# The band mask of a windowed attention laid by sixteen 32x32 bf16 products in place of four full ones, in an eight-core Trainium2 kernel

## The chip, the cores and the metric

The kernel runs on the 8 cores of one Trainium2 chip (two dies of four cores). Each core computes two of the 16 sequences with its own copy of the program, and no core waits for another. The metric is device time in microseconds, that of the slowest core. Times were taken for three runs. One more execution was profiled, and the profile's page is that of its slowest core, core 1.

## The reference, cut to what matters

Four layers work on x of shape (16, 128, 128): a cross attention with a state space convolution, a mixture of experts, a second cross attention, and last a stack of six blocks (`DEPTH = 6`), each a windowed self-attention followed by a gated feed-forward network. The change lies in that stack. Its attention has 16 heads of 64 and windows of 32 tokens, and a token sees its own window up to itself and part of the one before:

```
n, HEADS, DIM_HEAD, WINDOW = 128, 16, 64, 32      # n tokens of one sequence here
for i in range(DEPTH):
    q, k, v = split(shift_tokens(x) @ Wqkv[i])
    q, k = rotary(l2norm(q) * q_scale[i]), rotary(l2norm(k) * k_scale[i])
    sim = q @ k.T * 8.0                             # per head; i, j are tokens
    sim = where((i < j) | (i > j + WINDOW) | outside_the_two_windows, -max, sim)
    x = softmax(sim) @ v @ Wo[i] + x
    xn = layernorm(shift_tokens(x))
    a, gate = split(xn @ W1[i] + b1[i])
    x = (a * gelu(gate)) @ W2[i] + b2[i] + x
```

The kernel takes the scores of a head as one 128x128 matrix (128 queries by 128 keys) and adds a 128x128 band, which is zero where a key is seen and very negative elsewhere.

## The kernel before, in words

The program is written engine by engine: TensorE (`pe`), VectorE (`dve`), ScalarE (`act`), GpSimd (`pool`) and SyncE (`sp`) each have one list of steps in an order written out by hand, and they are held together by counting semaphores (`done[...]`). There is no scheduler. After a prologue, which holds the first three layers and ends at about 168 us, the last layer is a software pipeline over 12 *units*: unit n is sequence n % 2 in block n // 2. In one pass of the loop `for h in range(3, UNITS + 3)` TensorE works on three units at once: `late` (outputs, projection and feed-forward), `old` (spreading of the norms, values, scores) and `mid` (rows of q and k, sums of squares).

TensorE's order in one pass is: probs_turned(late, 3), outputs(late, 0), outputs(late, 1), projected, shifted, norms_spread(old), values(old), normed_turned(late), gate_up(late), **scores(old)**, linear_up(late), and then what ends the pass.

`scores(n)` fills the four PSUM banks of the tile pAB, one for each group of four heads, 128 partitions (queries) by 512 columns (four heads by 128 keys). First the band is laid with `start=True`: the bf16 identity as weights, and as the moving operand the band, which the tile `band_sb` holds four times side by side, 512 columns (L961). Then 32 fp32 products add q times k (L967), each on 32 of the array's 128 rows: the heads' features lie in row group g = partitions 32g to 32g+31, and that group writes bank g. L967 shows as 64 matmul records a unit, since an fp32 product is recorded twice, and a bf16 product once.

After scores, VectorE's maxima (L1636, tile nm) and ScalarE's exponentials (L1280) read pAB; `values_out` (L1242) is ScalarE's copy of the values, and xsT (L1268) the turned input of the next rows. The probabilities are scaled by GpSimd (L645), turned by TensorE (L1044) and copied to probT by ScalarE (L1288). `outputs(n, j)` (L1056) multiplies the values with eight heads' probabilities: it waits for the copies p(2j) and p(2j+1) of groups 2j and 2j+1, and for kmA or kmB, VectorE's products with the rotary tables (L1576). ScalarE makes the four copies in the order 0, 2, 1, 3. In the last unit (n = 11) two of these copies are made by VectorE instead.

Other lines that the text names: gate_up is L947 and linear_up L953, both 128x128 fp32 products; L1065 is the projection; L1614 is VectorE's norming of the keys (kn); L1021 sums squares with weights of 32 columns; L926 and L1035 are products at the end of the prologue, L926 with weights of 32 columns.

Shapes in the rows read as rows*columns of the weights, then partitions x columns of the moving operand.

Of the kernel before, what the change touches and what calls it, by code (L numbers as in the profile page):

```python
# [31 lines left out]
T = 128  # L32
# [41 lines left out]
UNITS = B * DEPTH  # L74
# [102 lines left out]
def flamingo(nc, a, out):  # L177

    with ExitStack() as ctx:
        def sb(name, shape, dt=F32):  # L180
            return ctx.enter_context(nc.sbuf_tensor(name, shape, dt))

        def sem(name):
            return ctx.enter_context(nc.semaphore(name))
# [10 lines left out]
        identb = sb("identb_sb", [128, 128], BF16)  # L195


        band = sb("band_sb", [128, 4, 128], BF16)
# [22 lines left out]
        LC = sb("LC", [128, DEPTH, L_ALL])  # L221
        B2 = sb("B2", [128, DEPTH, D])
        shift = sb("shift_sb", [128, 128])
        band0 = sb("band_f32", [128, 128])


        sq = part(4, 4 * T)
# [115 lines left out]
        def blocks(p):  # L343
# [3 lines left out]
        ld_setup, ld_first, ld_rows, ldc = sem("setup_constants_loaded"), sem("first_constants_loaded"), sem("row_constants_loaded"), sem("constants_loaded")  # L347
# [24 lines left out]
        done = {name: sem(name) for name in (  # L372
            "xsT", "kA", "kB", "qA", "qB", "ksqA", "ksqB", "qsqA", "qsqB", "kmA", "kmB", "qmA", "qmB", "kaddA", "kaddB", "qaddA", "qaddB", "ss",
# [29 lines left out]
        def group(g):  # L403

            return (pA, pB)[g // 2][:, g % 2, :]
# [88 lines left out]
        @block.sync  # L494
        def _(sp):
            sp.dma_start(R0[:, 0:R0_SETUP], a["r0"][0:R0_SETUP].partition_broadcast(128)).then_inc(ld_setup, 16)
            sp.dma_start(W0[:, 0:W0_SETUP], a["w0"][:, 0:W0_SETUP]).then_inc(ld_setup, 16)
            sp.dma_start(CO[:], a["cols"]).then_inc(ld_setup, 16)
            sp.dma_start(X[:], a["x"].rearrange("b t d -> t b d")).then_inc(s_x, 16)
            sp.dma_start(vm8[:], a["vmask"]).then_inc(ld_first, 16)  # L500
            sp.dma_start(ident[:], a["ident"]).then_inc(ld_first, 16)
            sp.dma_start(CX[:], a["ctx"].rearrange("p (b s) -> p b s", b=B)).then_inc(ld_first, 16)
            sp.dma_start(W0[:, W0_SETUP:W0_FIRST], a["w0"][:, W0_SETUP:W0_FIRST]).then_inc(ld_first, 16)
            sp.dma_start(tm8[:], a["tmask"]).then_inc(ld_first, 16)
            sp.dma_start(R0[:, R0_SETUP:], a["r0"][R0_SETUP:].partition_broadcast(128)).then_inc(ld_rows, 16)
            sp.dma_start(W0[:, W0_FIRST:W0_FILM], a["w0"][:, W0_FIRST:W0_FILM]).then_inc(ld_film, 16)
            sp.dma_start(W0[:, W0_FILM:], a["w0"][:, W0_FILM:]).then_inc(ldc, 16)
            sp.dma_start(shift[:], a["shift"]).then_inc(ldc, 16)
            sp.dma_start(band0[:], a["band"]).then_inc(ldc, 16)
            sp.dma_start(rope[:], a["rope"].rearrange("p (x k t) -> p x k t", x=2, k=3)).then_inc(ldc, 16)  # L510
            sp.dma_start(heads_sum[:], a["heads_sum"].rearrange("p (x m) -> p x m", x=2)).then_inc(ldc, 16)
            sp.dma_start(key_heads[:], a["key_heads"].rearrange("p (c m) -> p c m", c=4)).then_inc(ldc, 16)
            sp.dma_start(query_heads[:], a["query_heads"].rearrange("p (c m) -> p c m", c=4)).then_inc(ldc, 16)
            sp.dma_start(LC[:], a["l1_cols"].rearrange("p (l c) -> p l c", l=DEPTH)).then_inc(ldc, 16)
            sp.dma_start(B2[:], a["l1_b2"].partition_broadcast(128).rearrange("p (l d) -> p l d", l=DEPTH)).then_inc(ldc, 16)
            sp.dma_start(b2m[:], a["b2m"]).then_inc(ldc, 16)
            sp.dma_start(MW1[:], a["mw1"].rearrange("p (e f) -> p e f", e=NE)).then_inc(s_mw, 16)
            sp.dma_start(MW2[:], a["mw2"].rearrange("p (e c d) -> p e c d", e=NE, c=4)).then_inc(s_mw, 16)
            sp.dma_start(WL[:, 0, :], a["w_l1"][0]).then_inc(s_w[0], 16)
            sp.wait_ge(P4y.sem, P4y.at("y7", B - 1))  # L520
            sp.dma_start(WL[:, 1, :], a["w_l1"][1]).then_inc(s_w[1], 16)
            for l in range(2, DEPTH):
                sp.wait_ge(done["z"], (l - 2) * B + B)
                sp.dma_start(WL[:, l % 2, :], a["w_l1"][l]).then_inc(s_w[l % 2], 16)
            for b in range(B):
                sp.wait_ge(done["x"], UNITS - B + b + 1)
                sp.dma_start(out.rearrange("b t d -> t b d")[:, b:b + 1, :], X[:, b:b + 1, :]).then_inc(s_out, 16)
            sp.wait_ge(s_out, 16 * B)
            for l in range(2):
                sp.wait_ge(s_w[l], 16 * (DEPTH // 2))  # L530
# [211 lines left out]
        def _(pe):  # L742
# [213 lines left out]
            def scores(n):  # L956

                pe.wait_ge(V5o.sem, V5o.at("x_out", B - 1))
                pe.wait_ge(done["kn"], n + 1)
                for g in range(4):  # L960
                    pe.matmul(group(g), identb[:], band[:].rearrange("p a b -> p (a b)"), start=True, stop=False, skip_group_check=True)  # L961
                r = turns_of[n % 2].rearrange("p a (c t) -> p a c t", t=T)
                for c in range(4):
                    for half in range(2):
                        for g in range(4):
                            at = slice(32 * g, 32 * g + 32)
                            ins = pe.matmul(group(g)[:, 128 * c:128 * c + 128], r[at, 1 + half, c, :], r[at, 5 + half, c, :], start=False, stop=(c == 3 and half == 1),  # L967
                                            tile_position=(32 * g, 0), skip_group_check=True)
                ins.then_inc(done["S"], 1)
# [77 lines left out]
            def outputs(n, j):  # L1047

                if n == UNITS - 1:
                    array_kept_busy_last(f"outputs {j}")  # L1050
                pe.wait_ge(done[f"p{2 * j}"], n + 1)
                pe.wait_ge(done[f"p{2 * j + 1}"], n + 1)
                pe.wait_ge(done["km" + "BA"[j]], min(n + 2, UNITS))
                for h in range(8 * j, 8 * j + 8):
                    o, at = E * (h % 2), T * (h % 8 // 2)
                    ins = pe.matmul(bank[f"O{j}"][o:o + E, at:at + T], v[:, n % 2, E * h:E * h + E], probT[:, h, :], start=True, stop=True)  # L1056
                ins.then_inc(done[f"O{j}"], 1)
# [129 lines left out]
            x1_outputs(1)  # L1187
            x1_projected(1)
            scores(0)
            next_turned(1)  # L1190
            rows_of(1, 0, 0)
# [376 lines left out]
        def _(dve):  # L1568
# [112 lines left out]
            def ran(name, ins):  # L1681

                ins.then_inc(SV.sem, SV.step(name))
                dve.wait_ge(SV.sem, SV.at(name, 0))
# [193 lines left out]
            def bands():  # L1878

                dve.wait_ge(ldc, 16 * N_CONST)  # L1880
                ran("identb", dve.tensor_copy(identb[:], ident[:]))
                ran("band", dve.tensor_copy(band[:], band0[:].unsqueeze(1).to_broadcast([128, 4, 128])))

            def conv(b):

# [330 lines left out]
def constants():  # L2216

    i, j = np.arange(T)[:, None], np.arange(T)[None, :]
    band = np.where((j <= i) & (j >= i - WINDOW), 0.0, BIG16).astype(np.float32)
    of_row = np.arange(128)[:, None] // EH  # L2220
    sums = np.zeros((128, 2, 32), np.float32)
    for x in range(2):
        sums[:, x, 4 * x:4 * x + 4] = of_row == np.arange(4)[None, :]
    spread = np.zeros((4, 32, 4, 4, EH), np.float32)
    spread_q = np.zeros((4, 32, 4, 4, EH), np.float32)
    for c in range(4):
        for i in range(4):
            spread[c, 4 + i, c, i] = 1
            spread_q[c, i, c, i] = 1
    return {  # L2230
        "ident": np.eye(128, dtype=np.float32),
        "heads_sum": sums.reshape(128, 64), "key_heads": spread.reshape(128, 512), "query_heads": spread_q.reshape(128, 512),
        "band": band,
        "shift": np.eye(128, k=1, dtype=np.float32),
        "rope": rope_tables(),
    }
# [83 lines left out]
```

## Time and profile before

| | |
|---|---|
| time, three runs | 443.41 us median (442.44 to 443.8) |
| profiled execution | 443.89 us, of which the slowest core's span is 442.1 us |
| spans of the eight cores | 438.3 to 442.1 us |
| TensorE busy | 358.3 us, 81% of the span |
| VectorE, ScalarE, GpSimd busy | 279.3, 263.3 and 176.9 us |
| L961 (band), 48 products | 12.3 us busy |
| L967 (scores), 768 records | 24.8 us busy |

A span runs from a core's first instruction to its last; the time of an execution has 1.8 us more around it. A matmul's duration in the profile is its latency with the pipeline's fill and drain, so matmuls that follow each other overlap in the rows, and the step between their starts is what one costs in a stream. Semaphore waits are not counted as busy.

### The profile page before, as it was taken

To read this page: it belongs to the slowest core of one execution; us is meant where nothing else is said; L and a number is where in the kernel's file an instruction comes from. 1 tells how busy PE (TensorE), PEld (TensorE's weight loads), DVE (VectorE), ACT (ScalarE), POOL (GpSimd) and SP (SyncE) were. 2 spreads that over 40 slices of the span, in tenths; PEclk is the share of its full clock that TensorE was granted. 3 is DMA by queue.
4 is the path that set the end of the run, shared out by engine and by line. 5 is a ranking of instruction groups with operands and counts; after the bars stand their busy time and mean duration, and the time that the engine had idled before them with its cause. 6 is when DMAs were issued, how large, how long until landed. Compare 5 with 4: busy or idle time off the path is not lost.

```text
span 442.1 us, 9889 instructions; the slowest of 8 cores (438.3 to 442.1 us)
## 1 busy us (share of the span) xinstructions
PE 358.3 (81%) x3902; PEld 288.4 (65%) x3902; DVE 279.3 (63%) x739; ACT 263.3 (60%) x819; POOL 176.9 (40%) x187
## 2 busy tenths in 40 slices
PE   0041886779888696999999999999999999999987
PEld 0020755569768475868686868686868686868686
DVE  0697759454463765767676767575757575757562
ACT  5932212137683424767686868595959595959572
POOL 0009101224016071686382727272735353534400
PEclk9999999589999978999999999999999999999999
DMA  6998000000000600000060006000600060000000
GB/s 136 281 323 305 7 0 1 1 0 1 1 1 2 243 2 1 1 1 4 1 245 1 1 1 246 2 1 1 245 1 2 2 245 2 1 1 1 1 7 7
DMA packets 4322, 25.78 MB, mean 58 GB/s; under 512 B 971, under 2 KB 2228, under 8 KB 3252
## 3 DMA queue, kind: packets, MB, share of 16 engines
q1 hardware_dynamic: 4276, 25.14, 17.1%
q8 instruction: 31, 0.51, 0.5%
q14 instruction: 15, 0.12, 0.1%
HBM read 25.01 MB, written 0.13 MB: 57 GB/s over the span
## 4 chain that ended last, share of the span: by engine, by line
PE 43%; ACT 19%; DVE 7%; issue 2%; POOLq 0%; POOL 0%; ACTq 0%
ACT arena L1280 13%; PE pD L1056 6%; PE pAB L967 6%; PE pD L1065 5%; PE pC L1012 5%; PE pC L1021 4%; ACT arena L1274 3%; PE pD L947 3%; PE pAB L961 2%; DVE nm L1636 2%; PE pAB L1044 2%; PE pAB L1033 2%; ACT xnT L1248 1%; PE pC L1006 1%; PE pAB L885 1%
## 5 line engine op out<-in xcount | busy, mean ns | idle before, releaser
L645 POOL TENSOR_TENSOR arena<-arena,rsum 128x512 f32<-128x512 f32 x44 | 45.7, 1040 | 98.5 <-DVE rsum L1650 98.5
L1280 ACT ACTIVATE arena<-pAB,nm 128x128 f32<-128x128 f32 x192 | 68.4, 394 | 14.9 <-DVE nm L1636 14.9
L639 POOL TENSOR_TENSOR arena<-arena 128x512 f32<-128x512 f32 x48 | 60.0, 1270 | 19.2 <-DVE arena L1576 19.2
L1636 DVE TENSOR_REDUCE nm<-pAB 128x4 f32<-128x512 f32 x48 | 31.5, 680 | 38.4 <-PE pAB L967 38.4
L1280 ACT ACTIVATION_READ_ACCUMULATOR arena<-pAB,nm 128x1 f32 x192 | 44.8, 233 | 0.0
L1242 ACT COPY arena<-pC 128x512 f32<-128x512 f32 x24 | 13.9, 578 | 35.9 <-PE pC L1012 35.9
L1576 DVE TENSOR_TENSOR arena<-pC,tables 128x1024 f32<-128x1024 f32 x26 | 30.6, 1220 | 5.2 <-ACT arena L1274 5.2
L747 PE MATMUL pAB<-ident_sb,XD 128*128 128x128 f32 x2 | 0.9, 448 | 37.0 <-DVE XD L174 37.0
L1576 DVE TENSOR_TENSOR arena<-pD,tables 128x1024 f32<-128x1024 f32 x22 | 25.9, 1220 | 4.6 <-ACT arena L1274 4.6
L1006 PE MATMUL pC<-xsT,WL 128*128 128x128 f32 x208 | 26.6, 283 | 1.5 <-ACT xsT L1268 1.5
L1044 PE MATMUL pAB<-ident_sb,arena 128*128 128x128 f32 x192 | 27.6, 276 | 0.2
L1288 ACT COPY arena<-pAB 128x512 f32<-128x512 f32 x46 | 26.0, 677 | 2.9 <-PE pAB L1044 2.0
L1006 PEld LDWEIGHTS pC<-xsT,WL 128*128 128x128 f32 x208 | 25.3, 198 | 2.3 <-ACT xsT L1268 1.2
L967 PEld LDWEIGHTS pAB<-arena 32*128 32x128 f32 x768 | 22.5, 187 | 5.1 <-issue 5.1
L1425 ACT ACTIVATE arena<-pD,CO 128x128 f32<-128x128 f32 x64 | 18.1, 367 | 12.6 <-PE pD L877 9.9
L1056 PE MATMUL pD<-arena 128*64 128x128 f32 x384 | 24.7, 277 | 0.5
L747 PEld LDWEIGHTS pAB<-ident_sb,XD 128*128 128x128 f32 x2 | 0.4, 183 | 37.8 <-issue 37.8
L1012 PE MATMUL pC<-WL,xsT 128*128 128x512 f32 x48 | 24.9, 639 | 0.0
L967 PE MATMUL pAB<-arena 32*128 32x128 f32 x768 | 24.8, 277 | 0.0
L1065 PE MATMUL pD<-WL,arena 128*128 128x128 f32 x192 | 24.6, 282 | 0.0
L1065 PEld LDWEIGHTS pD<-WL,arena 128*128 128x128 f32 x192 | 22.3, 192 | 2.1 <-issue 1.9
L1056 PEld LDWEIGHTS pD<-arena 128*64 128x64 f32 x384 | 21.1, 136 | 3.9 <-issue 2.7
(332 smaller groups left out, 891.9 us busy)
## 6 DMA issues: line engine op xcount, KB each, us to landing
WL<-w_l SPq DMA_DIRECT2D x6, 2624.0 KB, 11.1
arena<-mw SPq DMA_DIRECT2D x1, 2048.0 KB, 15.2
WL<-mw SPq DMA_DIRECT2D x1, 2048.0 KB, 19.6
W<-w SPq DMA_DIRECT2D x1, 972.0 KB
R<-r SPq DMA_DIRECT2D x1, 840.0 KB, 10.9
W<-w SPq DMA_DIRECT2D x1, 568.0 KB, 13.4
rope_sb<-rope SPq DMA_DIRECT2D x1, 384.0 KB
B<-l_b SPq DMA_DIRECT2D x1, 384.0 KB
```

What stands on the lines that cost most here:

```text
L639: pool.tensor_tensor(r[:, 4 * x + 1 + half, :], r[:, 4 * x + 1 + half, :], r[:, 4 * x + 3 * (1 - half), :], ALU.add).then_inc(done[f"{name ...
L645: pool.tensor_tensor(prob[:, in_group(g), :], prob[:, in_group(g), :], rsum[:, in_group(g)].unsqueeze(2).to_broadcast([T, 4, T]), ALU.mult ...
L967: ins = pe.matmul(group(g)[:, 128 * c:128 * c + 128], r[at, 1 + half, c, :], r[at, 5 + half, c, :], start=False, stop=(c == 3 and half == ...
L1006: ins = pe.matmul(rows(n, name)[:, 128 * c:128 * c + 128], weight(n, W_QKV + x * INNER + 512 * half + 128 * c, 128), xsT[:], start=True, s ...
L1012: pe.matmul(bank[f"v{j}"], xsT[:], weight(n, W_QKV + 2 * INNER + 512 * j, 512), start=True, stop=True).then_inc(done[f"v{j}"], 1)
L1044: ins = pe.transpose(group(g)[:, 128 * i:128 * i + 128], prob[:, 4 * g + i, :], ident[:])
L1056: ins = pe.matmul(bank[f"O{j}"][o:o + E, at:at + T], v[:, n % 2, E * h:E * h + E], probT[:, h, :], start=True, stop=True)
L1065: ins = pe.matmul(bank["y"], oT[:, c, :], weight(n, W_O + D * c, D), start=(c == 0), stop=(c == 7))
L1280: ins = act.activation(prob[:, h, :], group(g)[:, 128 * (h % 4):128 * (h % 4) + 128], ACT.Exp, bias=nm[:, h:h + 1], accum_out=psums[:, h:h ...
L1288: act.copy(probT[:, in_group(g), :], chunks(group(g))).then_inc(done[f"p{g}"], 1)
L1576: dve.tensor_tensor(out_, src, tab, ALU.mult).then_inc(done[f"{name}m{b}"], 1)
L1636: dve.tensor_reduce(nm[:, in_group(g)], chunks(group(g)), AX.X, ALU.max, negate=True).then_inc(done[f"neg{g}"], 1)
```

## The change

The band is laid by sixteen products of 32x32 weights instead of four of 128x128. Product (w, g) uses rows 32g to 32g+31 of the array and its columns 32w to 32w+31, writes partitions 32w to 32w+31 of bank g, and streams 512 columns: four times the same 128 columns of the band, through a step of zero, for queries 32w to 32w+31. So that each row group finds all four slices, the host sends the band regrouped as 128 x 4 x 128 fp32, the 32 rows of a slice repeated on four partition groups. The fp32 tile that receives it grows from 128 to 512 columns, and VectorE's copy to bf16 reads 512 columns without a broadcast.

In `outputs`, the wait for p(2j) stays only in the last unit. In the others TensorE waits for p(2j+1) and km alone.

```diff
-        band0 = sb("band_f32", [128, 128])
+        band0 = sb("band_f32", [128, 4, 128])
...
-            sp.dma_start(band0[:], a["band"]).then_inc(ldc, 16)
+            sp.dma_start(band0[:], a["band"].rearrange("p (w t) -> p w t", w=4)).then_inc(ldc, 16)
...
                 pe.wait_ge(V5o.sem, V5o.at("x_out", B - 1))
                 pe.wait_ge(done["kn"], n + 1)
-                for g in range(4):
-                    pe.matmul(group(g), identb[:], band[:].rearrange("p a b -> p (a b)"), start=True, stop=False, skip_group_check=True)
+                for w in range(4):
+                    for g in range(4):
+                        at = slice(32 * g, 32 * g + 32)
+                        pe.matmul(group(g)[32 * w:32 * w + 32, :], identb[at, at], band[at, w, :].unsqueeze(1).to_broadcast([32, 4, 128]), start=True, stop=False,
+                                  tile_position=(32 * g, 32 * w), skip_group_check=True)
...
                 if n == UNITS - 1:
                     array_kept_busy_last(f"outputs {j}")
-                pe.wait_ge(done[f"p{2 * j}"], n + 1)
+                if n == UNITS - 1:
+                    pe.wait_ge(done[f"p{2 * j}"], n + 1)
                 pe.wait_ge(done[f"p{2 * j + 1}"], n + 1)
...
-                ran("band", dve.tensor_copy(band[:], band0[:].unsqueeze(1).to_broadcast([128, 4, 128])))
+                ran("band", dve.tensor_copy(band[:], band0[:]))
...
-        "band": band,
+        "band": np.tile(band.reshape(4, 32, T).transpose(1, 0, 2).reshape(32, 4 * T), (4, 1)),
```

On TensorE, around scores in one pass of the loop, the kernel before has these rows (each with the semaphores that it waits for; here a shape is the moving operand's, and an fp32 product counts once):

```order
L1089 MATMUL pD<-ident_sb,xn 128x128 [waits xn]
L947 MATMUL pD<-xnT,WL 128x128 [waits xnTo]
L947 MATMUL pD<-xnT,WL 128x128 x2
L961 MATMUL pAB<-band_sb,identb_sb 128x512 [waits kn,x1_out_dve]
L961 MATMUL pAB<-band_sb,identb_sb 128x512 x3
L967 MATMUL pAB<-arena 128x128 x32
```

At the same place the changed kernel has these:

```order
L1093 MATMUL pD<-ident_sb,xn 128x128 [waits xn]
L947 MATMUL pD<-xnT,WL 128x128 [waits xnTo]
L947 MATMUL pD<-xnT,WL 128x128 x2
L963 MATMUL pAB<-band_sb,identb_sb 32x512 [waits kn,x1_out_dve]
L963 MATMUL pAB<-band_sb,identb_sb 32x512 x15
L970 MATMUL pAB<-arena 128x128 x32
```

Nothing moved past anything else: twelve more products of the same 512 columns stand between gate_up and the score products.

On TensorE, around outputs in one pass, the kernel before has these rows:

```order
L1044 MATMUL pAB<-ident_sb,arena 128x128 [waits pm3]
L1044 MATMUL pAB<-ident_sb,arena 128x128 x3
L1056 MATMUL pD<-arena 64x128 [waits kmB,p1,p0]
L1056 MATMUL pD<-arena 64x128 x7
L1056 MATMUL pD<-arena 64x128 [waits kmA,p3,p2]
L1056 MATMUL pD<-arena 64x128 x7
```

At the same place the changed kernel has these:

```order
L1047 MATMUL pAB<-ident_sb,arena 128x128 [waits pm3]
L1047 MATMUL pAB<-ident_sb,arena 128x128 x3
L1060 MATMUL pD<-arena 64x128 [waits kmB,p1]
L1060 MATMUL pD<-arena 64x128 x7
L1060 MATMUL pD<-arena 64x128 [waits kmA,p3]
L1060 MATMUL pD<-arena 64x128 x7
```

The order is the same, and each of the two first products has one wait less.

## Rows read from the trace of the kernel before

**Rows 1.** Spans and mean granted TensorE clock of cores and dies.
```profile
core 1: 442.1 us, clock 0.966
core 4: 438.3 us, clock 0.977
```

**Rows 2.** The page's chain that ended last, shares of the span by engine.
```profile
PE 43%; ACT 19%; DVE 7%; issue 2%; POOLq 0%; POOL 0%; ACTq 0%
```

**Rows 3.** Chain that ended last, in one unit: start us, us, what.
```profile
258.76 0.92 PE pAB L961 x4
...
261.72 0.02 issue
261.75 0.70 DVE nm L1636
```

**Rows 4.** Timeline of that unit: start us, us, what, count [idle before <-releaser].
```profile
257.22 1.29 DVE L1614 SCALAR_TENSOR_TENSOR arena<-pAB,arena 128x512 f32<-128x512 f32 x2 [0.33 <-POOL arena L639]
257.83 0.94 PE L947 MATMUL pD<-xnT,WL 128*128 128x128 f32 x6 [0.55 <-ACT xnT L1248]
258.63 0.56 PEld L961 LDWEIGHTS pAB<-band_sb,identb_sb 128*128 128x128 bf16 x4
258.66 1.02 PE L961 MATMUL pAB<-band_sb,identb_sb 128*128 128x512 bf16 x4
259.61 2.07 PE L967 MATMUL pAB<-arena 32*128 32x128 f32 x64
261.11 0.57 ACT L1242 COPY arena<-pC 128x512 f32<-128x512 f32 x1
```

**Rows 5.** TensorE's timeline in a window of 35 ns, 259.605 to 259.64 us.
```profile
259.61 0.39 PE L967 MATMUL pAB<-arena 32*128 32x128 f32 x4
```

**Rows 6.** Line L961, then L967: duration ns min/median/max, first and last start.
```profile
L961 PE MATMUL pAB<-band_sb,identb_sb x48: 376/378/390, 168.3 to 416.7; 128*128 128x512 bf16 x48
L967 PE MATMUL pAB<-arena x768: 269/270/373, 169.3 to 418.8; 32*128 32x128 f32 x192
```

**Rows 7.** TensorE's timeline at full width, 32 columns, and after scores.
```profile
164.11 1.06 PE L1035 MATMUL pC<-rnT,key_heads_sb 128*128 128x128 f32 x8
165.10 1.08 PE L926 MATMUL pAB<-arena 77*32 77x128 f32 x32
251.47 2.05 PE L1065 MATMUL pD<-WL,arena 128*128 128x128 f32 x16
261.61 0.94 PE L953 MATMUL pD<-xnT,WL 128*128 128x128 f32 x6
```

**Rows 8.** Waits of the whole trace: us in total, times, longest us.
```profile
DVE nm L1636 <- PE pAB L967: 38.4, 12, 3.6
ACT arena L1280 <- DVE nm L1636: 14.9, 13, 5.6
```

**Rows 9.** Timeline around outputs: ScalarE, VectorE and TensorE.
```profile
248.15 1.21 ACT L1288 COPY arena<-pAB 128x512 f32<-128x512 f32 x2
...
247.94 2.36 DVE L1576 TENSOR_TENSOR arena<-pD,tables 128x1024 f32<-128x1024 f32 x2 [0.41 <-ACT arena L1274]
...
249.46 2.08 PE L1056 MATMUL pD<-arena 128*64 128x128 f32 x32
```

**Rows 10.** TensorE's timeline, the band of the first unit.
```profile
168.33 1.04 PE L961 MATMUL pAB<-band_sb,identb_sb 128*128 128x512 bf16 x4 [1.28 <-DVE X L2033]
```

**Rows 11.** Stretches: us, busy us (count) of PE, PEld, DVE, ACT, POOL, clock, DMA.
```profile
175.00:178.50 3.50, 3.50 (x20) 3.50 (x20) 1.24 (x4) 3.07 (x15) 2.63 (x3) 0.57 0.00 0
200.00:420.00 220.00, 205.79 (x2505) 163.23 (x2503) 148.29 (x331) 159.96 (x505) 109.46 (x110) 1.00 0.14 51
```

**Rows 12.** GB/s in 40 slices; the band's transfer (KB), and its copy (ns).
```profile
GB/s 136 281 323 305 7 0 1 1 0 1 1 1 2 243 2 1 1 1 4 1 245 1 1 1 246 2 1 1 245 1 2 2 245 2 1 1 1 1 7 7
...
band_f<-band SPq DMA_DIRECT2D x1, 64.0 KB
...
L1882 DVE CAST band_sb<-band_f x1: 427/427/427, 71.2 to 71.2; 128x512 bf16<-128x512 f32 x1
```

## The prediction, made before the changed kernel ran

> **What bounds the kernel now.** I began with the spans of the cores: 438.3 to 442.1 us, one program, no core waiting for another [rows 1]. The time is that of one core's dependent chain, and I read core 1. The page's chain that ended last gives TensorE 43% of the span, ScalarE 19% and VectorE 7% [rows 2]: no engine is the bound alone, the work goes round between them. So the next view is that chain in order of time, in one unit. The reader is to see that the band stands on it, and that the first maximum of the scores follows TensorE with 0.02 us of issue between [rows 3]. What TensorE saves there, the maxima see at once, if they and the exponentials behind them are otherwise ready.
>
> They are. VectorE stood idle before the scores' maxima in all 12 units, 38.4 us in total, so 3.2 us a unit [rows 8]. ScalarE is nearer: its wait for the first maxima was 14.9 us over 13 times with a longest of 5.6 us, so (14.9 - 5.6) / 12 = 0.78 us in an ordinary unit [rows 8]. In the unit shown the cause is plain: the values' copy ends at 261.11 + 0.57 = 261.68 us, the maximum at 261.75 + 0.70 = 262.45 us [rows 3, 4]. That copy stands in ScalarE's order behind the gelus of gate_up, which is ahead of the band, so it does not come earlier. **0.78 us a unit is the most that can be won at this place**; beyond it the exponentials would wait for ScalarE itself.
>
> Can the chain go round past the scores? The rotary products, the sums of squares, GpSimd's scaling and the keys' norm all start from squares or sums that ScalarE makes after this unit's exponentials, so they come earlier with them. The keys of the next scores were ready at 257.22 + 1.29 = 258.51 us, just before TensorE came (first weights 258.63) [rows 4]; that is close, but they lie ahead of the band, as gate_up does, and both shift alike.
>
> **What the band costs now.** Four products take 1.02 us, the last one 0.378 us, so they start (1.02 - 0.378) / 3 = 0.214 us apart [rows 4, 6]: 512 columns at 2.4 GHz, the granted clock being 1.00 from 200 to 420 us [rows 11]. The first starts at 258.66, the last at 258.66 + 3 x 0.214 = 259.30, and the first score product at 259.61 [rows 4]. That is 0.31 us after the last band product, of which 0.214 is its stream; the other 0.095 us is the change from full tiles to 32-row ones. The way back costs the same: the scores' last record starts at 259.61 + 2.07 - 0.27 = 261.41, linear_up at 261.61 [rows 4, 6, 7], 0.20 us, of which a stream of 128 columns is (1.06 - 0.27) / 7 = 0.11 [rows 7]. From the first band product to the first score product: **0.95 us**.
>
> **What sixteen tiles cost.** No product on 32x32 tiles stands in this trace, but both halves of the tiling do. Four row groups: 64 score records take 2.07 us, 16 full records (L1065) 2.05 us [rows 4, 7]; four run in the time of one. Four column groups: 32 records of 32 columns (L926) take 1.08 us, 8 full ones (L1035) 1.06 us [rows 7]; again four in the time of one, with four different moving operands on the same rows and one bank. The tiles of one group start close together: four span 0.39 us with a longest of 0.373, so about 0.007 us apart [rows 5, 6].
>
> If all sixteen run side by side, a unit goes as follows. gate_up's last record starts at 257.83 + 0.94 - 0.27 = 258.50 [rows 4] and streams 0.11. Now a change of tiles stands behind it, 0.095: first weights at about 258.70 instead of 258.63. First product 0.03 later, as now (258.63 to 258.66): 258.73. Fifteen steps of 0.007: the sixteenth starts at 258.83. Stream 0.214, change to the scores' tiles 0.095: first score product at 259.14, against 259.61. **Saving 0.47 us**, below ScalarE's 0.78. In the first unit TensorE was idle 1.28 us before the band, so the change of tiles ahead of it is hidden [rows 10]: 0.53 us. Sum over 12 units: 11 x 0.47 + 0.53 = **5.7 us**.
>
> The ends of the unknown: at best no step between starts, 0.1 us more a unit, 6.9 us in all. At worst one product after another, 16 x 0.214 = 3.4 us instead of 0.86, 12 x 2.6 = 31 us more. I take the near end, since each direction is shown to be fully parallel and the sixteen share neither a block of the array nor a piece of PSUM (four banks by four partition groups).
>
> **The waits of outputs.** In the unit shown ScalarE's third copy, p1, ends at 248.15 + 1.21 = 249.36 and outputs begins at 249.46 [rows 9], 0.10 us later, where the maxima begin 0.02 us after TensorE's work [rows 3]. p0 was copied first and is never the last to come, so the wait removed is always already met; what goes is its handling behind p1, worth 0 to 0.06 us. For the second half, kmA comes at 247.94 + 2.36 = 250.30 us, about when TensorE is through the first half of its 2.08 us [rows 9], so part of the gain is lost there. I take 0.02 us in 11 units, 0.2 us.
>
> **The transfer.** The band grows from 64 KB [rows 12] to 256, 192 KB more ahead of the later constants and expert weights. At the 305 to 323 GB/s of the loading slices this is 0.6 us. The fifth slice, from 44 us, has 7 GB/s, so all of it has landed by about then, and VectorE's copy of the band runs at 71.2 us [rows 12]. That cover hides it: 0 us. Without it, it would be 0.6 us once. VectorE's copy writes 128x512 as before, 0.43 us [rows 12], and its first reader starts at 168.33 us [rows 10]: 0.
>
> **Sum.** 5.7 + 0.2 = 5.9 us off the profiled execution's 443.89 us gives 438.0. The median of the three runs is 0.48 us lower, so I forecast **437.5 us**.
>
> **Rivals.**
> *Half of it comes.* The streams run in two rounds, or another step catches up. Two rounds cost 0.214 more: 0.26 us saved a unit, 3.1 + 0.2 us, **440.1 us**. For it: four bf16 streams in each of four row groups at once are not shown anywhere. Against: L926 runs four fp32 streams on the same rows.
> *The tiling doesn't do what it says.* Only row groups overlap, in four rounds: 4 x 0.214 is the stream of now, and the new change of tiles ahead costs 0.07 us: 12 x 0.07 = 0.8, less 0.2: **444.0 us**, no change. Against it stand L926's 32 records in 1.08 us.
> *Slower: weights can't be loaded into rows that compute.* The order has w outermost, so the fifth product loads into rows on which the first still streams. If it waits for that stream to end and the array to empty, three times 0.095 + 0.03 us come on top of four rounds: 0.375 + 0.07 = 0.44 us a unit, 12 x 0.44 = 5.3, less 0.2: **448.5 us**. It decides from the point at which tiles of the same rows refuse a load; half of this price would still be slower. Against it: L926's four tiles hold the same 77 rows, and its 32 records could not take 1.08 us with such waits. The Trainium skill states this rule in "TensorE: Matmul & The Clock Gate", Part 3, The mechanism: weight loads overlap running matmuls only where the row group differs. By that rule this change would be slower; L926's row speaks against it for tiles 128 or 77 rows high.
> The same page, under its measured speedups, has sixteen 32x32 tiles of 512 columns run 10.6 times faster than one by one. By that figure, as an estimate, 3.4 us would become 0.32, close to the 0.31 (0.10 + 0.214) reached above. No row here shows it.
>
> **The clock.** From 175 to 178.5 us TensorE's mean granted clock was 0.57, so mostly at the lower of its levels, 1.2 GHz [rows 11]. The first unit's band lies just ahead of it, and TensorE will have some 0.5 us less work there. If this brings one more such stretch or takes this one away, it is worth about half of it, 3.5 / 2 = 1.7 us either way. From 200 us on the clock was whole, with TensorE busy in 205.8 of 220 us [rows 11]; 5 us less of that should not matter.
>
> **How the numbers follow.** All sixteen side by side: 0.74, with a range of its own from 436.0 to 439.2 (1.2 us for the steps and 0.3 us for the waits below the forecast, the clock's 1.7 us above). Half of it: 0.10. No change: 0.07. Slower by refused loads: 0.06; one by one, or several stretches of low clock, 0.03. A measurement of this kernel tells a change from none at about 0.3%, 1.3 us. Faster by more than that: the first two cases, 0.84. Same: 0.07. Slower: 0.09. The range for eight in ten is 436.0 to 441.0: it takes in the first two cases and leaves out no change and slower.
>
> **What the changed profile would show.** Sixteen records of the band in about 0.48 us (0.10 + 0.378) in place of 1.02; first band to first score product 0.41 us in place of 0.95; first band product 0.23 us after gate_up's last start, in place of 0.16; a period of about 22.0 us a unit in place of (416.7 - 0.6 - 168.3) / 11 = 22.5 [rows 6]; ScalarE's wait for the first maxima about 0.3 us in place of 0.78; outputs 0.05 to 0.10 us after p1's copy. About 0.7 or 1.1 us for the sixteen would mean two or four rounds. The forecast is wrong if the period shrinks less than the band does, since then ScalarE's copy or the keys became late, or if the sixteen take longer than the four.

## The result, and the profile after

| | kernel before | changed kernel |
|---|---|---|
| median | 443.86 us (10 runs, from 442.44) | 438.39 us (10 runs, from 437.62) |
| ratio | 1 | **0.9873**, 95% interval 0.9856 to 0.9891 |
| profiled execution | 443.89 us | 437.32 us |
| slowest core's span | 442.1 us | 435.5 us |

The changed kernel is faster by 5.5 us in the medians, 1.27%. One of its ten executions took 472.07 us, in a slower state in which the four cores of one die show a lower clock, and the ratio compares executions without it. The profiled execution fell by 6.6 us, more than the medians did; the section on the clock says where the difference probably lies.

The page of the changed kernel: first the chain's shares by engine (before: [rows 2]), then the groups of ScalarE's exponentials and VectorE's maxima with the idle time before them (before: [rows 8]).

```profile
span 435.5 us, 10177 instructions; the slowest of 8 cores (431.5 to 435.5 us)
...
PE 41%; ACT 20%; DVE 8%; issue 2%; POOLq 0%; POOL 0%; ACTq 0%
...
L1284 ACT ACTIVATE arena<-pAB,nm 128x128 f32<-128x128 f32 x192 | 68.4, 394 | 8.3 <-DVE nm L1640 8.3
...
L1640 DVE TENSOR_REDUCE nm<-pAB 128x4 f32<-128x512 f32 x48 | 31.5, 680 | 31.8 <-PE pAB L970 31.8
```

VectorE waited 38.4 us for the scores before and 31.8 now: 6.6 us over 12 units, 0.55 a unit. ScalarE waited 14.9 us for the maxima and waits 8.3.

The chain that ended last, in the same unit as [rows 3] (start us, us, what):

```profile
255.62 0.94 PE pD L947 x6
256.56 0.36 PE pAB L963 x16
256.92 2.04 PE pAB L970 x64
258.96 0.02 issue
258.98 0.70 DVE nm L1640
```

The links are the same, and only the band's has shrunk, from 0.92 us to 0.36. The timeline of that unit (answers to [rows 4, 5]) shows the records behind it:

```profile
255.62 0.94 PE L947 MATMUL pD<-xnT,WL 128*128 128x128 f32 x6 [0.55 <-ACT xnT L1252]
256.49 0.14 PEld L963 LDWEIGHTS pAB<-band_sb,identb_sb 32*32 32x32 bf16 x16
256.49 0.43 PE L963 MATMUL pAB<-band_sb,identb_sb 32*32 32x512 bf16 x16
256.85 2.07 PE L970 MATMUL pAB<-arena 32*128 32x128 f32 x64
...
258.90 0.57 ACT L1246 COPY arena<-pC 128x512 f32<-128x512 f32 x1
258.98 0.69 DVE L1640 TENSOR_REDUCE nm<-pAB 128x4 f32<-128x512 f32 x1 [2.68 <-PE pAB L970]
259.71 0.37 ACT L1284 ACTIVATE arena<-pAB,nm 128x128 f32<-128x128 f32 x1 [0.24 <-DVE nm L1640]
```

Line L963 as a whole (durations min/median/max in ns, first and last start; before: [rows 6]):

```profile
L963 PEld LDWEIGHTS pAB<-band_sb,identb_sb x192: 87/88/88, 168.3 to 410.1; 32*32 32x32 bf16 x192
L963 PE MATMUL pAB<-band_sb,identb_sb x192: 384/385/387, 168.3 to 410.1; 32*32 32x512 bf16 x192
```

The reader is to see three things. Sixteen products span 0.43 us, of which 0.385 is the latency of one, so they start (0.43 - 0.385) / 15 = 0.003 us apart. From the first of them to the first score product it is 0.365 us (256.49 to 256.85) where it was 0.95. And the first and last starts of L963 lie 241.8 us apart; less the first interval, which the section on the clock treats, the starts of the score products come every 21.94 us in the traces, against 22.49.

The band accounts for this whole step. From the start of gate_up's last record to the first score product it was 1.12 us in the steady units (0.166 to the first band product and 0.953 behind it) and is 0.57 (0.205 and 0.365), 0.55 us less.

The stages, read on every core of each profiled execution from the starts of the first score product S(n) of a unit, as means over the cores:

| kernel | start to S(0) | S(0) to S(1), mean and extremes | S(1) to S(11) | S(11) to end |
|---|---|---|---|---|
| before | 167.1 us | 22.99 (22.36 to 23.44) | 224.9 | 25.1 |
| changed | 166.4 us | 22.98 (21.81 to 24.34) | 219.4 | 25.1 |

In the ten units from S(1) to S(11) the change gives its 0.55 us each, 5.5 us. In the first interval, which should shrink by the same 0.55, nothing is left on average.

The larger transfer shows in the page's GB/s line (before: [rows 12]):

```profile
GB/s 147 266 302 353 18 0 1 2 0 2 1 2 2 208 41 2 2 2 2 2 247 3 2 2 248 2 2 2 234 17 2 2 239 13 2 2 0 3 7 8
```

18 GB/s in the fifth slice instead of 7: the loads end a little later, and nothing waits there. The stage to S(0) did not grow.

### The profile page after: what moved, and what is told of

Its sections match the earlier page's. It is cut to its first block, busy times and chain, and to the rows that moved or that the text cites. A ratio compares the mean times of both kernels' runs of the same rounds, so it can differ in the third digit from the quotient of the medians.

```text
span 435.5 us, 10177 instructions; the slowest of 8 cores (431.5 to 435.5 us)
## 1 busy us (share of the span) xinstructions
PE 351.7 (81%) x4046; PEld 286.4 (66%) x4046; DVE 279.3 (64%) x739; ACT 263.4 (60%) x819; POOL 177.0 (41%) x187
## 4 chain that ended last, share of the span: by engine, by line
PE 41%; ACT 20%; DVE 8%; issue 2%; POOLq 0%; POOL 0%; ACTq 0%
ACT arena L1284 13%; PE pD L1060 6%; PE pAB L970 6%; PE pD L1069 5%; PE pC L1015 5%; ACT arena L1278 3%; PE pC L1024 3%; PE pD L947 3%; DVE nm L1640 2%; PE pAB L1047 2%; PE pAB L1036 2%; ACT xnT L1252 1%; PE pAB L885 1%; PE pD L1077 1%; PE pC L1009 1%
## 5 line engine op out<-in xcount | busy, mean ns | idle before, releaser
L1640 DVE TENSOR_REDUCE nm<-pAB 128x4 f32<-128x512 f32 x48 | 31.5, 680 | 31.8 <-PE pAB L970 31.8
L1015 PE MATMUL pC<-WL,xsT 128*128 128x512 f32 x48 | 24.7, 635 | 0.1
L1069 PE MATMUL pD<-WL,arena 128*128 128x128 f32 x192 | 24.6, 282 | 0.0
```

The source lines that it names most:

```text
L1015: pe.matmul(bank[f"v{j}"], xsT[:], weight(n, W_QKV + 2 * INNER + 512 * j, 512), start=True, stop=True).then_inc(done[f"v{j}"], 1)
L1069: ins = pe.matmul(bank["y"], oT[:, c, :], weight(n, W_O + D * c, D), start=(c == 0), stop=(c == 7))
L1640: dve.tensor_reduce(nm[:, in_group(g)], chunks(group(g)), AX.X, ALU.max, negate=True).then_inc(done[f"neg{g}"], 1)
```

## The experiments

### Which of the two edits pays

The band alone, with both waits kept:

```diff
-                if n == UNITS - 1:
-                    pe.wait_ge(done[f"p{2 * j}"], n + 1)
+                pe.wait_ge(done[f"p{2 * j}"], n + 1)
```

> The tiled band alone, both waits of outputs kept in every unit. Theory 1, the band is the whole gain: in the profile the step from first band product to first score product stays 0.365 us and the period of a unit stays 21.93 to 21.94 us, since the second half of outputs starts when kmA comes, with or without the wait for p0; the time is that of the changed kernel, ratio to the kernel before 0.987. Rival, the dropped waits pay 0.02 to 0.06 us a unit as my prediction had it: period 21.96 to 22.00 us, ratio about 0.988.

Measured: ratio 0.9876 (0.9854 to 0.9897). S(1) to S(11) takes 219.5 us, 21.95 a unit, 0.01 us more than in the changed kernel.

The waits alone, in the kernel before (the reverse of that diff):

> The kernel before with only the waits for p0 and p2 dropped outside the last unit. Theory 1: no gain, period 22.47 to 22.49 us, ratio 1.000 within 0.1%, outputs' second half starting 0.115 us after kmA as before. Rival: 0.02 to 0.06 us a unit, period 22.43 to 22.47 us, ratio 0.9985 to 0.9995.

Measured: ratio 0.9996 (0.9982 to 1.001); S(1) to S(11) 224.9 us, as before. **The waits are worth nothing that shows; the band is the whole gain.** What took the wait's place is in the timeline of the changed kernel around outputs (before: [rows 9]):

```profile
245.47 2.35 ACT L1292 COPY arena<-pAB 128x512 f32<-128x512 f32 x4
245.73 2.36 DVE L1580 TENSOR_TENSOR arena<-pD,tables 128x1024 f32<-128x1024 f32 x2 [0.41 <-ACT arena L1278]
247.20 0.85 PEld L1060 LDWEIGHTS pD<-arena 128*64 128x64 f32 x16 [0.24 <-ACT arena L1292]
247.20 2.13 PE L1060 MATMUL pD<-arena 128*64 128x128 f32 x32
248.20 0.88 PEld L1060 LDWEIGHTS pD<-arena 128*64 128x64 f32 x16 [0.15 <-issue]
```

In the kernel before, the loads of the first half and the first load of the second:

```profile
249.43 0.88 PEld L1056 LDWEIGHTS pD<-arena 128*64 128x64 f32 x16 [0.25 <-issue]
...
250.41 0.13 PEld L1056 LDWEIGHTS pD<-arena 128*64 128x64 f32 x1
```

The second half of outputs loads its first weights at 248.20, 0.11 us after VectorE ends kmA (245.73 + 2.36 = 248.09). Before, kmA came at 250.30, and the second half's first load at 250.41, the same 0.11. The first half's first load follows the end of p1's copy by 0.05 us in place of 0.07, so the dropped wait did save 0.017 us there, but the first half then waits that much longer for the second: the 32 records take 2.13 us in place of 2.08. So p1 sets when the first half begins and kmA when the second does, and the change removed neither wait.

If so, an earlier kmA should pay. ScalarE squares the keys' half A first, but VectorE's rotary products take B first:

```diff
                 if old < UNITS:
-                    squared(old, 1, 0)
                     squared(old, 1, 1)
+                    squared(old, 1, 0)
...
-                for i, name in enumerate(("ksqA", "ksqB", "qsqA", "qsqB")):
+                for i, name in enumerate(("ksqB", "ksqA", "qsqA", "qsqB") if n else ("ksqA", "ksqB", "qsqA", "qsqB")):
                     pe.wait_ge(done[name], n + 1)
-                    x, half = 1 - i // 2, i % 2
+                    x, half = 1 - i // 2, "AB".index(name[3])
```

> The changed kernel with ScalarE squaring the keys' half B before half A in all units but the first, and TensorE summing them in that order. VectorE's rotary products take B first, so kmB and kmA come about 0.47 us earlier. Theory 1, kmA is what took the place of the dropped wait: outputs' second half starts as soon as the first is through, 0.03 to 0.10 us a unit earlier, period 21.84 to 21.91 us, ratio to the kernel before 0.984 to 0.987. Rival, kmA is not what outputs waits for: period unchanged at 21.93 us.

Measured: ratio 0.9803 (0.9781 to 0.9825), S(1) to S(11) 217.8 us, 21.78 a unit. Its timeline at the same place:

```profile
245.20 2.36 DVE L1580 TENSOR_TENSOR arena<-pD,tables 128x1024 f32<-128x1024 f32 x2
245.43 2.35 ACT L1292 COPY arena<-pAB 128x512 f32<-128x512 f32 x4
247.16 1.73 PEld L1060 LDWEIGHTS pD<-arena 128*64 128x64 f32 x32 [0.24 <-ACT arena L1292]
247.16 1.97 PE L1060 MATMUL pD<-arena 128*64 128x128 f32 x32
```

kmA now ends at 247.56, well ahead of the second half. The 32 records take 1.97 us in place of 2.13 and TensorE's load row is one piece: the wait for kmA is shown as the cause. The gain of 0.155 us a unit is above the 0.03 to 0.10 that I gave. It makes 1.7 us over eleven units, while the ratio fell by 0.007 (0.002 either way in each ratio), 3.1 us; the rest is not in the steady units. In the profile the mean stage to S(0) was 0.5 us shorter than in the changed kernel and the first interval 0.3, and what brought that isn't shown.

### Which part of the tiling pays

The same sixteen products in the other order, row groups outermost:

```diff
-                for w in range(4):
-                    for g in range(4):
+                for g in range(4):
+                    for w in range(4):
```

> The changed kernel with the sixteen products in the other order: the four column groups of one row group one after another. Theory 1, any tile can load while any other streams, on the same rows too: sixteen starts 3.3 ns apart, first band product to first score product 0.365 us, ratio to the kernel before 0.987. Rival, loads into a row group that computes are refused or slow and the order with the row groups alternating hides it: gaps between products of one row group, up to three times 0.1 to 0.3 us more a unit, ratio 0.99 to 1.01.

Measured: ratio 0.9856 (0.9832 to 0.9881). Its timeline:

```profile
279.66 0.14 PEld L963 LDWEIGHTS pAB<-band_sb,identb_sb 32*32 32x32 bf16 x16
279.66 0.43 PE L963 MATMUL pAB<-band_sb,identb_sb 32*32 32x512 bf16 x16
280.02 2.07 PE L970 MATMUL pAB<-arena 32*128 32x128 f32 x64
```

0.43 us again for the sixteen, 0.36 to the scores. Four products that follow each other on the same 32 rows start as close as any, and all sixteen loads lie within 0.14 us, less than one stream of 0.214. The rival of refused loads is out: by the rule of the Trainium skill, "TensorE: Matmul & The Clock Gate", Part 3, The mechanism, loads should overlap running products only where the row group differs, and this row shows them overlapping on the same row group.

Row groups without column groups, sixteen products of 32x128 tiles whose weights (`placed`, sent behind the band by the host) put 32 rows at their place:

```diff
-                        pe.matmul(group(g)[32 * w:32 * w + 32, :], identb[at, at], band[at, w, :].unsqueeze(1).to_broadcast([32, 4, 128]), start=True, stop=False,
-                                  tile_position=(32 * g, 32 * w), skip_group_check=True)
+                        pe.matmul(group(g), placed[at, w, :], band[at, w, :].unsqueeze(1).to_broadcast([32, 4, 128]), start=(w == 0), stop=False,
+                                  tile_position=(32 * g, 0), skip_group_check=True)
```

> Sixteen products again, but on 32x128 tiles, four for each bank that add up (weights: the 32 rows of the identity placed at their columns, sent from the host). Row groups run side by side, column groups cannot. Theory 1: four rounds of 0.214 us and, since the tiles are those of the scores, no change of tiles in between: first band product to first score product about 0.86 us, period about 22.42 us, ratio 0.997 to 0.999: nearly the whole gain is gone, so it is the column groups that pay. Rival, the gain comes from fewer columns of weights or from leaving full tiles: most of the gain stays, ratio 0.987 to 0.990.

Measured: ratio 0.9985 (0.9971 to 1.0).

```profile
281.38 1.04 PE L964 MATMUL pAB<-band_sb,placed_sb 32*128 32x512 bf16 x16
282.26 1.95 PE L971 MATMUL pAB<-arena 32*128 32x128 f32 x64
```

1.04 us for the sixteen, four rounds: (1.04 - 0.374) / 3 = 0.222 us each, with the 0.374 us latency of one. S(1) to S(11) is 223.5 us, 1.4 less than before and not 5.5: without the column groups most of the gain is gone. What is left, 0.14 us a unit, is the net of three pieces. The scores follow 0.874 us after the first band product in place of 0.953. The change of tiles now stands ahead of the band, which starts 0.04 us later behind gate_up. And the score products, with no change of tiles just ahead of them, take 1.95 us in place of 2.07, which is also why S(11) to the end is 25.0 us in place of 25.1.

The band laid twice:

```diff
-                for w in range(4):
+                for w in [0, 1, 2, 3] * 2:
```

> The changed kernel with the sixteen products laid twice (32 products; each tile is loaded and streamed a second time, with the same result). Price of one more round in place. Theory 1: the second sixteen follow one stream (0.214 us) behind the first, first band product to first score product 0.365 + 0.214 = 0.58 us, period 22.15 us, ratio to the kernel before 0.993. Rival, reloading a tile that just streamed costs its own load and drain: 0.1 us more, 0.68 us, period 22.25 us, ratio 0.995.

Measured: ratio 0.9894 (0.9865 to 0.9922).

```profile
280.35 0.65 PE L963 MATMUL pAB<-band_sb,identb_sb 32*32 32x512 bf16 x32
280.93 2.07 PE L970 MATMUL pAB<-arena 32*128 32x128 f32 x64
```

0.58 us to the scores in place of 0.365, and S(1) to S(11) 221.6 us, 0.22 us a unit more: one stream of 512 columns, and nothing that shows for the second load. The two stretches are what was said; the ratio came 0.004 below, and 0.993 lies just outside its interval. That is 1.6 us outside the steady units, whose cause isn't shown; the part ahead of them varies by more than that (S(0) lies between 164.8 and 168.1 us on the eight cores of this profile).

### How much more could be won here

Without the band (the mask is left out of the computation, and the first score product of each region starts it):

```diff
-                for w in range(4):
-                    for g in range(4):
-                        at = slice(32 * g, 32 * g + 32)
-                        pe.matmul(group(g)[32 * w:32 * w + 32, :], identb[at, at], band[at, w, :].unsqueeze(1).to_broadcast([32, 4, 128]), start=True, stop=False,
-                                  tile_position=(32 * g, 32 * w), skip_group_check=True)
...
-start=False, stop=(c == 3 and half == 1)
+start=(half == 0), stop=(c == 3 and half == 1)
```

> The changed kernel without the band (the mask is left out; the first score product of each bank starts it). The scores would come 0.365 us earlier a unit, but ScalarE's values' copy ends only 0.24 us ahead of the exponentials now. Theory 1, that copy is the next bound: period shrinks by 0.20 to 0.24 us, to 21.70 to 21.74 us, ScalarE's wait for the first maxima falls to about zero in an ordinary unit, ratio to the kernel before 0.980 to 0.982. Rival, ScalarE is no bound: period 21.57 us, ratio 0.977.

Measured: ratio 0.9744 (0.9718 to 0.977), S(1) to S(11) 215.8 us, 21.58 a unit: the whole 0.36 us, and the rival is right. The timeline shows why my reading of ScalarE's slack was wrong:

```profile
258.46 0.69 DVE L1635 TENSOR_REDUCE nm<-pAB 128x4 f32<-128x512 f32 x1 [2.31 <-PE pAB L965]
...
258.74 0.57 ACT L1241 COPY arena<-pC 128x512 f32<-128x512 f32 x1
259.20 0.37 ACT L1279 ACTIVATE arena<-pAB,nm 128x128 f32<-128x128 f32 x1
```

The exponential starts at 259.20, while the copy's row runs to 259.31. In eleven units of this trace it starts 0.465 us into the copy, which is also the shortest step between two copies that follow each other. So ScalarE begins an instruction about 0.46 us into such a copy, and the idle time that the profile shows leaves out some 0.11 us of slack. Here that slack is just used up: the maximum ends at 259.15.

### The clock in the first interval

What the medians lack against the profiled execution can't be read directly, since the timed executions left no traces. The two profiles show where a gain can be lost: not in the ten steady units, which are alike on all cores, but between S(0) and S(1), where TensorE's clock is granted at its lower level on most cores. Core 4 and core 6 of the changed kernel (us, busy us (count) of PE, PEld, DVE, ACT, POOL, then clock):

```profile
164.00:180.00 16.00, 13.78 (x170) 12.32 (x172) 8.61 (x17) 9.72 (x41) 5.93 (x6) 0.68 0.00 1
...
164.00:180.00 16.00, 12.76 (x200) 10.61 (x201) 10.90 (x25) 10.85 (x43) 7.54 (x8) 1.00 0.01 2
```

Core 4 has a mean of 0.68 in these 16 us, which is 10 us at 1.2 GHz, and its interval takes 24.34 us. Core 6 was at 2.4 GHz throughout and takes 21.81. Before, the same interval took 22.36 us on the core without a stretch of low clock there and 22.9 to 23.4 on the others. The slowest core of each profile had one stretch of 3.4 us of low clock there, from 174.6 us before and from 174.4 in the changed kernel, and both paid the same for it, 0.54 and 0.55 us (22.90 against 22.36, and 22.36 against 21.81). So their difference holds the whole gain, 12 x 0.55 = 6.6 us, while the mean core's interval did not shrink.

Twelve fp32 products of zeros fill the idle stretches around S(0); `array_kept_busy(4, 0, 4)` issues four of them into pA, `zeros_run` into pC:

```diff
             x1_projected(1)
+            array_kept_busy(4, 0, 4)
             scores(0)
+            zeros_run(4)
             next_turned(1)
+            zeros_run(4)
             rows_of(1, 0, 0)
...
+            def zeros_run(n):
+
+                for _ in range(n):
+                    pe.matmul(pC[:, 0, 0:128], zeros[:], zeros[:], start=True, stop=True)
```

> The changed kernel with twelve products of zeros in TensorE's idle time around the first unit's scores (four ahead of them, four behind, four behind next_turned). Theory on the clock, that the rest of the gain is lost where TensorE runs at 1.2 GHz between 165 and 179 us, on some cores for 10 us since the idle stretches there: the low clock behind 164 us goes, the first interval between score products is 21.8 to 21.9 us on every core in place of 21.8 to 24.3, and the slowest core's time falls by 1 to 2 us against the changed kernel, ratio to the kernel before 0.982 to 0.985. Rival, the low clock there doesn't come from idleness: intervals up to 24.3 us stay, ratio 0.987.

Measured: ratio 0.9788 (0.9762 to 0.9814). The interval is 21.80 to 21.83 us on all eight cores. On its slowest core:

```profile
148.00:164.00 16.00, 11.84 (x120) 9.15 (x118) 12.90 (x24) 6.05 (x8) 8.60 (x7) 0.89 0.16 67
164.00:180.00 16.00, 15.31 (x222) 12.87 (x220) 10.95 (x24) 10.45 (x42) 6.97 (x7) 1.00 0.01 2
```

TensorE is busy in 15.3 of the 16 us from 164 and the clock is whole there, as it is on the other seven cores.

The same zeros in the kernel before:

> The kernel before with the same twelve products of zeros. Theory: with the low clock of the first interval out of both, the change is worth its full 12 x 0.55 = 6.6 us: first interval 22.36 us on every core, period 22.49 us, ratio to the kernel before 0.994 to 0.996 (the zeros pay less here, since here the interval was 22.4 to 23.4 us and not 21.8 to 24.3), and the changed kernel with zeros stands 6.4 to 6.8 us below this one. Rival, the change lost nothing through the clock: this kernel gains as much from the zeros as the changed one did, 3 us, ratio 0.993, and the two stand 5.5 us apart.

Measured: ratio 0.9959 (0.9945 to 0.9974), the interval 22.34 to 22.37 us on all cores. So zeros pay 0.4% before and 0.9% after (0.9788 against 0.9873), and the two kernels with zeros stand 0.017 in the ratio apart, about 7.6 us, 1.3 either way. The 6.4 to 6.8 us expected lie at the lower edge of that, and the 5.5 us of the rival below it. With the clock whole there in both, the first interval too shrinks by 22.35 - 21.81 = 0.54 us. The mean core's span falls from 438.8 to 431.6 us, 7.2 us, of which S(0) to the end is 6.0 and the first band itself 0.6; the other 0.6 lies ahead of both, where the two kernels differ only in the band's transfer and its copy; it was there by 141 us.

The mean interval was above its clean value by 0.64 us before (22.99 - 22.35) and by 0.51 with the waits alone, but by 1.17 in the changed kernel, 1.36 with the band alone and 1.76 with row groups outermost. With keys' half B first it was 1.01. The kernels with the tiled band all lose more to the clock there, in one profiled execution of each, eight cores. That the first unit's shorter band brings it is not shown: the row tiles, whose band takes 0.87 us, lost 0.97 (23.19 - 22.22). The zeros show that work in TensorE's idle time around the first unit takes the low clock away; why the tiled kernels had more of it stays open.

### The best version

Keys' half B first and the twelve zeros together:

> The changed kernel with both: keys' half B squared first, and the twelve products of zeros around the first unit's scores. If the two pay in different places (0.145 us in each of 11 units, and the low clock of the first interval), they add up: period 21.79 us, first interval 21.65 us on every core, ratio to the kernel before 0.975, about 433.0 us. If they hide one another, it stays at 0.979.

Measured: ratio 0.9793 (0.9776 to 0.9809), median 434.47 us. The intervals add up as expected (21.67 and 217.9 us, 1.6 us less than with the zeros alone), but the time does not: in this profile S(0) came at 166.8 us on average, 1.4 later than there. Every core also had 3 to 7 us of low clock between 151 and 160 us, and I took that for the cause.

So fourteen more products of zeros went ahead of the first unit's sums of squares, where TensorE waits 3.7 us for VectorE:

```diff
             rows_of(0, 1, 0)
+            array_kept_busy(3, 1, 14)
             squares_summed(0)
```

> The kernel with both and fourteen more products of zeros in the 3.7 us in which TensorE waits ahead of the first unit's sums of squares. If that idle stretch is what brings the low clock near 152 us on all cores: no stretch at 1.2 GHz from 140 us on, the first score product about 0.5 to 1 us earlier, ratio 0.973. If not: as the kernel with both, 0.975.

Measured: ratio **0.9767** (0.9752 to 0.9782), median 433.47 us, the fastest version. Its slowest core:

```profile
148.00:164.00 16.00, 13.39 (x147) 11.15 (x146) 12.90 (x24) 6.05 (x8) 8.60 (x7) 1.00 0.17 68
164.00:180.00 16.00, 15.31 (x222) 13.01 (x222) 11.34 (x25) 10.45 (x42) 7.30 (x8) 1.00 0.01 2
```

The clock is whole from 148 us until the last 3 us on all eight cores, S(0) comes at 165.2 us on average and the spans lie within 1.2 us (429.5 to 430.7). The ratio expected was 0.973, and the median is 1.0 us below that of the kernel with both. But the low clock had cost little, as marks ahead of it show (means over the eight cores, in us):

| profile | first product pAB<-ident_sb,XD | first product pC<-ident_sb,XD | from there to the first band product |
|---|---|---|---|
| zeros alone | 26.8 | 140.4 | 24.6 |
| both | 28.1 | 141.7 | 24.7 |
| both, fourteen more | 26.8 | 140.3 | 24.5 |

The kernel with both was 1.3 us late at 27 us already, and that is nearly all of its later S(0). The kernel with the zeros alone had as much low clock near 152 us, 3.4 us on seven cores and 6.8 on one. On every core of these three profiles with a single stretch of 3.4 us the last column reads 24.5 us, as without any. Only the longer stretches cost something, 0.4 to 0.9 us. So the fourteen products took the low clock away and saved 0.2 us on the mean core. The other 1.4 us between the last two profiles lies in a start that differs from profile to profile, and how much of the 1.0 us in the medians is the zeros' isn't shown.

## Why the prediction was right, and where its steps missed

**Sign and size.** 437.5 us was forecast, 438.39 measured, within the likeliest case's own range. Two errors lie behind that, of opposite sign, so it is in part luck that it came out so near.

**Side by side.** The step on which all rested held. That four rows times four columns of tiles run together was concluded from two rows of the trace that each showed one direction, and both the changed kernel and the other order show it.

**The size of the band's saving: 0.47 us a unit, measured 0.55.** The term mis-sized is the step between starts and the load. I took 0.007 us a product from the fp32 score tiles; the bf16 ones, recorded once each, start 0.003 apart, 0.05 us less over fifteen. And I added 0.03 us from the first load to the first product, from the full tiles before; after a change of tiles the product's row starts at once with the load, 0.03 us less. The change of tiles itself was right: gate_up's last record starts 0.21 us ahead of the first band product, 0.11 of stream and 0.095. Over twelve units this is 0.9 us more gain than said.

**The waits: 0.02 us a unit, measured 0 to 0.01.** I saw kmA come as the second half of outputs was due and said part of the gain would be lost there. All of it was: kmA sets the start of the second half, so an earlier first half brings nothing.

**ScalarE's copy as a limit of 0.78 us.** Wrong as a number: without the band 0.91 us a unit was won in all (22.49 to 21.58). The idle time before an instruction understates the slack where the one before it overlaps with it. It cost nothing here, since the saving stayed below either.

**The clock: 1.7 us either way.** This is where the other error lies. I kept it for the range, while it belonged in the sum: the first interval's mean fell by 0.01 us in place of 0.55, and the time is that of the slowest of eight cores, of which one had 10 us of low clock in this profile and one two stretches of 3.4. I priced one such stretch at half its length, 1.7 us; a single one of 3.4 us cost 0.5 to 1.1 us, and the 10 us cost 2.5. This fits medians that show 5.5 us and not the 6.6 of the profiled execution, whose slowest core had the same short stretch before and after. For the timed executions themselves it is concluded, not shown.

**The transfer** was hidden, as said.

The rivals: the half gain and the four rounds are excluded by 0.43 us for the sixteen products, the refused loads by the other order. What four rounds cost, 444.0 us in the prediction, is near what the row tiles gave, 443.51 us; they save the change of tiles between band and scores, which my sum for that case had kept.

## What to carry to other kernels

Where a product's weights are an identity, or block diagonal in blocks of 32, the four blocks for each of four banks can be laid as sixteen 32x32 products. Streaming 512 columns to four banks then costs one stream instead of four, if each row group finds its operand on its own partitions. A dropped wait gains nothing where another wait just behind it, here for kmA, ends as late as before. Look at the granted clock of all cores around a step before counting its gain, since what is won there can be lost to the clock close by. And before a late stage in one profile is put down to a cause, look whether the core was late already ahead of it.

## What the runs showed of the hardware that was not expected

- Sixteen 32x32 bf16 products of 512 columns start 0.003 us apart and are followed by other tiles 0.365 us after the first start: 0.05 for the starts, 0.214 for the stream, 0.10 for the change. One after another, sixteen such streams of 0.214 us would be 3.4 us, as an estimate.
- Loading the sixteen tiles a second time costs nothing beyond the stream: 32 products took 0.215 us more than 16, one stream.
- A change between tile shapes costs about 0.095 us behind the last stream: full to 32x32, 32x32 to 32x128 and 32x128 to full all show it. The score products behind a change also took 0.115 us longer than those of the row tiles, which had none just ahead (2.07 against 1.95 us).
- ScalarE starts its next instruction about 0.465 us into a copy whose row lasts 0.57.
- One wait less on a TensorE product that already waits for two others brought its first load 0.017 us sooner (0.051 against 0.068 us behind ScalarE's copy, with and without the band's change).
- In the fastest version, products of zeros in TensorE's idle time went with a granted clock of 2.4 GHz on all eight cores from 148 us to past the first interval.
- A stretch of 3.4 us at 1.2 GHz cost 0.5 to 1.1 us in the first interval, and nothing that shows near 152 us in the tiled kernels with the zeros (24.5 us with and without it).
